# A gated cross-attention block on eight cores: context and x loaded as longer rows and earlier, the first key-bias sums taken after the first head's scores

## The chip, the cores and the metric

The kernel runs on the 8 cores of one Trainium2 chip. Each core computes one of the 8 batch elements by itself; nothing is sent between cores. The metric is the device time of the slowest core in microseconds (us). A core has TensorE (PE: matrix products and transposes into PSUM), VectorE (DVE), ScalarE (ACT), GpSimd (POOL), SyncE (SP, which here only issues transfers) and 16 DMA engines that all queues share.

## The reference

Per batch element: `x` has 256 tokens of 128 numbers, the context has 1601 keys of 128 numbers, and there are 16 heads of 64. All data are float32.

```
x = x + tanh(g_xattn) * attention(layernorm(x), ctx)     # 16 heads, softmax over all 1601 keys, no mask
x = x + tanh(g_ffn)   * ffn(layernorm(x))                # one shared and 7 routed experts of width 352, top 2
q = ln(x) Wq + bq;  k = ctx Wk + bk;  v = ctx Wv + bv;  scores = q k / 8
```

Nothing in it depends on the order of the keys, and each token of `x` is treated by itself.

## The kernel before

The kernel is written engine by engine, with semaphores between the engines; each engine runs its instructions in the order of its own program. Products are made of three passes: a value is split into a rounded part (`_hi`, on ACT, or the first part on POOL) and the rest (`_lo`, on DVE, or the second part on POOL), and `split3` multiplies first by first, then the mixed pairs.

Keys are never formed. For head n the query is multiplied by Wk (`queries`), giving `qT`, which meets the transposed context `ctxT` in `score_chunk(n, qt, c)`: for each of two query tiles `qt`, four chunks `c` of 512, 290, 512 and 288 keys, each into its own PSUM bank of `S`. The part of a score that comes from bk does not depend on the key, so it is one number for a query and a head, `cb`, which goes into the shift of the exponential. It comes from `Wq*bk` summed over a head (`q_times_bk` on POOL, `g_parts` on DVE: a reduction into `G`, a copy into the first part of `G_s`, a subtraction into the second), a product with the normalised x on PE (`q_dot_bk`, six instructions), and two DVE instructions (`c_sum`). For heads 0 and 1 that is `(0)`, for the other fourteen heads `(1)`.

The start of the program is what the change touches. SP issues the loads in the order of its program, ACT issues four more (`wq_raw` and `wk_raw` of the first pair of heads, bq, bk). PE first runs some transposes of a constant (`keep_warm`, L1205), then transposes wk, the normalised x, the biases (`brow`, L1219), the context in four groups (`transpose_ctx`, L1070; groups 0 to 2 hold 512 keys each, group 3 holds 65), and makes `qp` (`queries_pair(0)`) and `qT` (`queries(0)`), whose third pass waits for the second part of `qp` on DVE (`qp_lo(0)`, L694). Then come the scores of head 0. The row maxima of the four chunks (`chunk_maximum`, `row_maximum`) and `cb` give the shift (`exp_shift`), and ACT makes the exponentials (L538). PE starts the scores of query tile 1 when the first exponential of tile 0 is done, since they use the same banks. Between the two, PE makes the first values (`first_values(0)` in the bank PV, `first_values(1)` in QO) and transposes three more pieces of wk (`transpose_wk(1)`). The bank PV is also the one of `qT` for head 0 and of `q_dot_bk(0)`; `first_values(0)` waits until `c_sum(0)` has read it (`c0_free`), and on ACT the copy of the first values stands ahead of the first exponential.

POOL splits the weights into parts in the order in which they land. The context sits in `ctx_raw[p, t, :]`, key tile t, partition p.

Of the kernel before, what the change touches and what calls it, by code (L numbers as in the profile page):

```python
# [31 lines left out]
P = 128  # L32
# [106 lines left out]
def build(nc, x, ctx, g_xattn, g_ffn, Wq, bq, Wk, bk, Wv, bv, Wo, bo,  # L139
# [106 lines left out]

    xv = x.rearrange("(t p) d -> p t d", p=P)
    ov = out.rearrange("(t p) d -> p t d", p=P)
    flat = lambda w: w.rearrange("d h f -> d (h f)")
# [28 lines left out]
    def _(sp):  # L278
        def load_ctx(g):
            t0, m = CTX_GROUPS[g]  # L280
            if g < 3:
                sp.dma_start(ctx_raw[:, t0:t0 + m, :], ctx[t0 * P:(t0 + m) * P, :].rearrange("(t p) d -> p t d", p=P)
                             ).then_inc(ctx_loaded[g], 16)
            else:
                sp.dma_start(ctx_raw[0:KLAST, t0, :], ctx[t0 * P:SK, :]).then_inc(ctx_loaded[g], 16)
# [9 lines left out]
        sp.dma_start(x1[:, :, :], xv).then_inc(x_loaded, 16)  # L295
        load_ctx(0)
        for a in range(2):
            sp.dma_start(brow[2 * NP:2 * NP + H, a * DH:(a + 1) * DH], bv).then_inc(bias_loaded, 16)
        sp.dma_start(bk_all[:, PAIR0], bk_rows[:, PAIR0].to_broadcast([P, P])).then_inc(bk0_loaded, 16)
        load_ctx(1)  # L300
        sp.dma_start(wv_raw[:, QUAD0], flat(Wv)[:, QUAD0]).then_inc(wv0_loaded, 16)
        load_ctx(2)
        load_ctx(3)
        sp.dma_start(wq_raw[:, REST], flat(Wq)[:, REST]).then_inc(wq_loaded, 16)
# [25 lines left out]
    def _(pool):  # L330
# [22 lines left out]
        def split_weight(parts, raw, cols, done):  # L353
            two_parts(parts[:, 0, cols], parts[:, 1, cols], raw[:, cols], ones[:, 0:1].to_broadcast([P, cols.stop - cols.start]), done)
# [9 lines left out]
        pool.wait_ge(wq0_loaded, 16)  # L364
        split_weight(wq_s, wq_raw, PAIR0, wq_split)
        pool.wait_ge(bk0_loaded, 16)
        pool.wait_ge(wq_split, 1)
        q_times_bk(PAIR0)
        pool.wait_ge(wv0_loaded, 16)
        split_weight(wv_s, wv_raw, QUAD0, wv_split)  # L370
        pool.wait_ge(wq_loaded, 16)
# [279 lines left out]
    def _(dve):  # L651
# [65 lines left out]
        def g_parts(i):  # L717

            h0, h1 = C_HEADS[i]
            dve.wait_ge(g_mult, i + 1)  # L720
            dve.tensor_reduce(G[:, h0:h1], qbk[:, h0 * DH:h1 * DH].rearrange("p (h f) -> p h f", f=DH), AX.X, ALU.add).then_inc(g_step, 1)
            dve.wait_ge(g_step, 3 * i + 1)
            dve.tensor_copy(G_s[:, 0, h0:h1], G[:, h0:h1]).then_inc(g_step, 1)
            dve.wait_ge(g_step, 3 * i + 2)
            dve.tensor_tensor(G_s[:, 1, h0:h1], G[:, h0:h1], G_s[:, 0, h0:h1].bitcast(F32), ALU.subtract).then_inc(g_step, 1)
# [86 lines left out]
        last.then_inc(t_free, 1)  # L812
        g_parts(0)
        qp_lo(0)
# [5 lines left out]
        for n in range(H):  # L820
            chunk_maximum(n, 0, 0)
            if n == 0:
                ctx_lo(3)
                c_sum(0)
            else:
                den_sum(n - 1)
# [6 lines left out]
            chunk_maximum(n, 0, 3)  # L833
            row_maximum(n, 0)
            if n >= 2:
                den_gate(n - 2)
# [196 lines left out]
    def _(pe):  # L1033
# [195 lines left out]
        for n in range(H):  # L1229
            score_chunk(n, 0, 0)  # L1230
            if n == 0:
                q_dot_bk(0)
                transpose_ctx(3)
            else:
                transpose_probs(n - 1, 3)
# [6 lines left out]
            score_chunk(n, 0, 3)  # L1242
            if n == 0:
                first_values(0)
                first_values(1)
                transpose_wk(1)
            else:
                transpose_probs(n - 1, 5)
                for ticket in v_tickets(n - 1)[1]:
                    values(*ticket)  # L1250
                weighted_values(n - 1, 0)
# [148 lines left out]
```

## Time and profile before

| | us |
|---|---|
| median of 3 runs (268.08 to 269.88) | 268.38 |
| the profiled execution | 268.7 |
| its slowest core (5), first to last instruction | 266.9 |
| its fastest core (3) | 262.7 |
| PE busy on core 5 | 254.0 (95%) |
| DVE busy | 207.6 (78%) |
| ACT busy | 175.0 (66%) |
| POOL busy | 108.2 (41%) |

The time of an execution is 1.8 us more than the span of its slowest core. PE is busy in nearly all slices of the span; only in the first tenth of the span is it often idle. The cores run the same program on data of the same size, so that a difference between their spans comes from waits and clocks, not from work.

### The profile page before, as it was taken

How to read it: one execution, taken by the hardware profiler on the slowest of the kernel's cores; microseconds unless marked ns; L12 is line 12 of the kernel's file. 1: busy time of each engine (PE TensorE's matmuls, PEld its weight loads, DVE VectorE, ACT ScalarE, POOL GpSimd, SP SyncE). 2: the span in 40 equal slices, each digit the busy share in tenths (PEclk: the TensorE clock that was granted, in tenths of full speed). 3: DMA queues.
4: the chain of work that ended last, by engine and by line, in shares of the span. 5: the costliest groups of instructions: out<-in, count | busy, mean ns of one | idle time of the engine just before them, and what ended most of it. 6: DMA issues, size and time to landing. Idle time of an engine off the chain costs nothing.

```text
span 266.9 us, 5248 instructions; the slowest of 8 cores (262.7 to 266.9 us)
## 1 busy us (share of the span) xinstructions
PE 254.0 (95%) x1835; PEld 233.6 (88%) x1835; DVE 207.6 (78%) x520; ACT 175.0 (66%) x368; POOL 108.2 (41%) x118
## 2 busy tenths in 40 slices
PE   5799999999999999999999999999998999889995
PEld 4588789999999999999999999999986888889994
DVE  2357998878887988787879887878779799539975
ACT  2225776777677667776777777777775767446763
POOL 4179871333333545151518060615194427440000
PEclk9959999999999999999999999999999999999999
DMA  4696000000140020000000200000004020200000
GB/s 92 186 240 100 2 2 4 0 0 2 25 139 0 4 81 0 2 1 2 0 2 0 82 2 0 2 0 4 0 19 145 2 81 2 81 2 0 4 1 20
DMA packets 11657, 8.91 MB, mean 33 GB/s; under 512 B 1566, under 2 KB 11120, under 8 KB 11632
## 3 DMA queue, kind: packets, MB, share of 16 engines
q1 hardware_dynamic: 11312, 8.44, 12.3%
q8 instruction: 15, 0.25, 0.3%
q10 hardware_dynamic: 320, 0.14, 0.2%
q14 instruction: 10, 0.08, 0.1%
HBM read 8.45 MB, written 0.13 MB: 32 GB/s over the span
## 4 chain that ended last, share of the span: by engine, by line
PE 81%; DVE 7%; DMA 4%; ACT 3%; issue 1%; POOL 1%; SPq 1%; DVEq 0%; POOLq 0%
PE S L1039 25%; PE PV L1184 16%; PE T L1161 16%; PE QO L1039 9%; PE S L1320 4%; DMA ctx_raw<-in_ctx 4%; PE QO L1194 2%; DVE cmax L754 2%; PE T L1320 2%; PE PV L1352 2%; ACT probs L538 1%; DVE probsT L750 1%; PE QO L1352 1%; POOL w_over L413 1%; DVE dsum L772 1%
## 5 line engine op out<-in xcount | busy, mean ns | idle before, releaser
L1039 PE MATMUL S<-ctxT,qT 128*128 128x512 f32 (+2 forms) x384 | 90.5, 365 | 0.6 <-ACT probs L538 0.6
L524 ACT ACTIVATE probsT<-T 128x512 fp32r<-128x512 f32 x94 | 56.4, 601 | 44.2 <-PE T L1161 44.1
L754 DVE TENSOR_REDUCE cmax<-S 128x1 f32<-128x512 f32 (+2 forms) x128 | 70.2, 568 | 17.3 <-PE S L1039 15.7
L1039 PEld LDWEIGHTS S<-ctxT,qT 128*128 128x128 f32 x384 | 63.1, 194 | 7.2 <-ACT probs L538 0.8
L1161 PE MATMUL T<-ident,probs 128*128 128x128 f32 (+1 forms) x406 | 63.2, 275 | 2.2 <-DVE probsT L750 1.9
L425 POOL TENSOR_TENSOR vs<-vstage,ones 128x512 fp32r<-128x512 f32 (+1 forms) x24 | 23.2, 968 | 97.0 <-ACT vstage L500 97.0
L750 DVE TENSOR_TENSOR probsT<-T,probsT 128x512 fp32r<-128x512 f32 x94 | 62.3, 679 | 0.0
L538 ACT ACTIVATE probs<-S,shift 128x802 f32<-128x802 f32 x64 | 59.0, 929 | 0.5 <-DVE shift L768 0.2
L1184 PE MATMUL PV<-probsT,vs 128*128 128x256 f32 (+1 forms) x416 | 57.0, 284 | 0.1
L1161 PEld LDWEIGHTS T<-ident,probs 128*128 128x128 f32 (+1 forms) x406 | 48.5, 140 | 9.6 <-DVE probsT L750 2.6
L1184 PEld LDWEIGHTS PV<-probsT,vs 128*128 128x128 f32 (+1 forms) x416 | 51.4, 188 | 0.6 <-issue 0.3
L427 POOL TENSOR_TENSOR vs<-vstage,vs 128x512 fp32r<-128x512 f32 (+1 forms) x24 | 28.6, 1191 | 1.9
L1039 PE MATMUL QO<-wv_s,ctxT 128*128 128x256 f32 (+1 forms) x138 | 22.2, 294 | 0.0
L1039 PEld LDWEIGHTS QO<-wv_s,ctxT 128*128 128x128 f32 (+1 forms) x138 | 17.6, 184 | 0.0
L500 ACT ACTIVATE vstage<-QO 128x512 f32<-128x512 f32 (+1 forms) x24 | 13.5, 563 | 4.0 <-PE QO L1039 2.9
L789 DVE SCALAR_TENSOR_TENSOR x<-QO,rden,x 128x128 f32<-128x128 f32 x32 | 9.7, 345 | 5.5 <-PE QO L1194 5.4
L538 ACT ACTIVATION_READ_ACCUMULATOR probs<-S,shift 128x1 f32 x64 | 13.1, 205 | 0.0
L413 POOL TENSOR_TENSOR w_over<-w_raw,w_over 128x960 fp32r<-128x960 f32 x5 | 11.2, 2245 | 3.5 <-ACT w_over L609 2.5
L1194 PE MATMUL QO<-wo,o_sb 128*128 128x128 f32 x64 | 10.1, 281 | 0.7 <-ACT o_sb L543 0.7
L410 POOL TENSOR_TENSOR w_over<-w_raw,ones 128x960 fp32r<-128x960 f32 x3 | 5.4, 1785 | 12.8 <-PE QO L1039 6.9
L694 DVE SCALAR_TENSOR_TENSOR qp<-QO,bcol,qp 128x256 fp32r<-128x256 f32 x8 | 3.9, 483 | 7.7 <-ACT qp L483 7.7
L1205 PE MATMUL S<-ident 128*128 128x128 f32 x45 | 8.1, 343 | 1.7 <-POOL ident L335 1.7
(182 smaller groups left out, 308.9 us busy)
## 6 DMA issues: line engine op xcount, KB each, us to landing
w_raw<-in_L_ffn_routed_gate SPq DMA_DIRECT2D x7, 176.0 KB, 2.3
w_raw<-in_L_ffn_routed_up SPq DMA_DIRECT2D x7, 176.0 KB, 2.4
wo<-in_L_xattn_Wo SPq DMA_DIRECT2D x2, 512.0 KB, 11.9
w_raw<-in_L_ffn_routed_down SPq DMA_DIRECT2D x14, 64.0 KB, 2.2
ctx_raw<-in_ctx SPq DMA_DIRECT2D x3, 256.0 KB, 8.7
wq_raw<-in_L_xattn_Wq SPq DMA_DIRECT2D x1, 448.0 KB, 10.0
probs<-in_L_xattn_bk SPq DMA_DIRECT2D x1, 448.0 KB, 10.8
wk_raw<-in_L_xattn_Wk SPq DMA_DIRECT2D x1, 448.0 KB, 8.3
```

Of the source, the lines that this page charges most:

```text
L413: pool.tensor_tensor(w[:, 1, full], w_raw[:, k, full], w[:, 0, full].bitcast(F32), ALU.subtract)
L425: pool.tensor_tensor(part(0), raw, ones[0:n, 0:1].unsqueeze(2).to_broadcast([n, m * QH, DH]), ALU.mult).then_inc(v_step, 1)
L427: pool.tensor_tensor(part(1), raw, part(0).bitcast(F32), ALU.subtract).then_inc(v_split, 1)
L524: act.activation(probsT[:, n % 2, 0, kt:kt + 4, qt * P:(qt + 1) * P], bank.rearrange("p (m q) -> p m q", m=4), ACT.Copy).then_inc(signal, 1)
L538: act.activation(probs[:, u % 3, at:at + w], S[:, 2 * part:2 * part + 2, :].rearrange("p c n -> p (c n)")[:, 0:w], ACT.Exp, bias=shift[:, ...
L750: dve.tensor_tensor(part(1), bank.rearrange("p (m q) -> p m q", m=4), part(0).bitcast(F32), ALU.subtract).then_inc(signal, 1)
L754: dve.tensor_reduce(cmax[:, qt, c:c + 1], S[:, c, 0:CHUNKS[c][2]], AX.X, ALU.max).then_inc(chunk_max, 1)
L1039: last = pe.matmul(o, stationary(s), moving(m), start=start and i == 0, stop=stop and i == 2)
L1161: last = pe.transpose(bank[0:w, i * P:(i + 1) * P], probs[:, (2 * n + qt) % 3, kt * P:kt * P + w], ident[:, :])
L1184: last = pe.matmul(PV[:, 0:SQ], vs[0:w, q % 2, kt, a, :, :].rearrange("p s f -> p (s f)"), probsT[0:w, n % 2, s, kt, :], start=(kt == 0 an ...
L1194: last = pe.matmul(QO[:, t * D:(t + 1) * D], o_sb[:, n % 2, t * P:(t + 1) * P], wo2[:, n, :], start=True, stop=True)
L1320: last = pe.matmul(o[0:n, :], expert(e)[:, s, part * HID + at:part * HID + at + n], xnT[:, m, :], start=(i == 0), stop=(i == 2))
```

## The change

Five edits, all in the first 25 us of the program:

1. A context group of 512 keys is read as `(p t)` where it was `(t p)`: partition p then holds four consecutive keys, which is one piece of 2 KB in memory, where it held four pieces of 512 bytes. The order of the keys within a group changes with it. The last group (65 keys) is as it was.
2. `x` and the output are read and written in the same manner: two consecutive tokens, 1 KB in one piece, in a partition. The output is still stored in two transfers of 512-byte rows.
3. SP issues the four context groups directly behind x, ahead of bv, the pair-0 row of bk and the first quarter of Wv.
4. POOL splits the first quarter of Wv before it multiplies Wq by bk for pair 0.
5. `g_parts(0)` and `c_sum(0)` on DVE and `q_dot_bk(0)` on PE move behind the first four score chunks and their maxima.

```diff
-    xv = x.rearrange("(t p) d -> p t d", p=P)
-    ov = out.rearrange("(t p) d -> p t d", p=P)
+    xv = x.rearrange("(p t) d -> p t d", p=P)
+    ov = out.rearrange("(p t) d -> p t d", p=P)
@@ load_ctx
-                sp.dma_start(ctx_raw[:, t0:t0 + m, :], ctx[t0 * P:(t0 + m) * P, :].rearrange("(t p) d -> p t d", p=P)
+                sp.dma_start(ctx_raw[:, t0:t0 + m, :], ctx[t0 * P:(t0 + m) * P, :].rearrange("(p t) d -> p t d", p=P)
@@ SP
-        load_ctx(0)
+        for g in range(4):
+            load_ctx(g)
...
-        load_ctx(1)
         sp.dma_start(wv_raw[:, QUAD0], flat(Wv)[:, QUAD0]).then_inc(wv0_loaded, 16)
-        load_ctx(2)
-        load_ctx(3)
@@ POOL
+        pool.wait_ge(wv0_loaded, 16)
+        split_weight(wv_s, wv_raw, QUAD0, wv_split)
         pool.wait_ge(bk0_loaded, 16)
         pool.wait_ge(wq_split, 1)
         q_times_bk(PAIR0)
-        pool.wait_ge(wv0_loaded, 16)
-        split_weight(wv_s, wv_raw, QUAD0, wv_split)
@@ DVE
-        g_parts(0)
         qp_lo(0)
...
                 ctx_lo(3)
-                c_sum(0)
...
             row_maximum(n, 0)
+            if n == 0:
+                g_parts(0)
+                c_sum(0)
@@ PE
             score_chunk(n, 0, 0)
             if n == 0:
-                q_dot_bk(0)
                 transpose_ctx(3)
...
             score_chunk(n, 0, 3)
             if n == 0:
+                q_dot_bk(0)
                 first_values(0)
```

On DVE, from the last instruction that needs the biases to the shift of head 0, before (L721 to L725 are `g_parts`, L735 and L737 `c_sum`, L694 is `qp_lo`, L754 a chunk's maximum, L758 the row's):

```order
8 L721 TENSOR_REDUCE G<-wq_raw 128x2
9 L723 CAST G_s<-G 128x2
10 L725 TENSOR_TENSOR G_s<-G,G_s 128x2
11 L694 SCALAR_TENSOR_TENSOR qp<-QO,bcol,qp 128x256
12 L689 TENSOR_TENSOR ctxT<-T,ctxT 128x512
13 L703 TENSOR_TENSOR qT<-PV,qT 128x256
14 L689 TENSOR_TENSOR ctxT<-T,ctxT 128x512 x2
15 L754 TENSOR_REDUCE cmax<-S 128x1
16 L689 TENSOR_TENSOR ctxT<-T,ctxT 128x65
17 L735 TENSOR_SCALAR c_lo<-PV 128x2x2
18 L737 SCALAR_TENSOR_TENSOR cb<-PV,c_lo 128x2x2
19 L754 TENSOR_REDUCE cmax<-S 128x1 x3
```

The same stretch after the change, from the maxima on:

```order
14 L752 TENSOR_REDUCE cmax<-S 128x1 x3
15 L756 TENSOR_REDUCE nmax<-cmax 128x1
16 L719 TENSOR_REDUCE G<-wq_raw 128x2
17 L721 CAST G_s<-G 128x2
18 L723 TENSOR_TENSOR G_s<-G,G_s 128x2
19 L733 TENSOR_SCALAR c_lo<-PV 128x2x2
20 L735 SCALAR_TENSOR_TENSOR cb<-PV,c_lo 128x2x2
21 L766 TENSOR_SCALAR shift<-nmax,cb 128x1
```

The five instructions now stand between the row's maximum and the shift, and `qp_lo` follows the biases directly.

On PE, from the first score chunk to the first values, after the change (before, the six rows with `G_s` and `cprod` stood behind the first chunk, ahead of the transpose of `ctx_raw`):

```order
12 L1038 MATMUL S<-ctxT,qT 128x512 x3
13 L1069 MATMUL T<-ident,ctx_raw 128x65
14 L1038 MATMUL S<-ctxT,qT 128x290 x3
15 L1038 MATMUL S<-ctxT,qT 128x512 x3
16 L1038 MATMUL S<-ctxT,qT 128x288 x3
17 L1102 MATMUL PV<-G_s,xnT 128x4
18 L1103 MATMUL PV<-G_s,xnT 128x2
19 L1104 MATMUL PV<-cprod,ones 128x2
20 L1102 MATMUL PV<-G_s,xnT 128x4
21 L1103 MATMUL PV<-G_s,xnT 128x2
22 L1104 MATMUL PV<-cprod,ones 128x2
23 L1038 MATMUL PV<-wv_s,ctxT 128x256 x6
```

The products with `G_s` now stand directly ahead of the first values, and all of PE's later work is behind them.

## Rows read from the trace of the kernel before

**Rows 1.** The page's first line: the slowest core is 5, the fastest 3.

```profile
span 266.9 us, 5248 instructions; the slowest of 8 cores (262.7 to 266.9 us)
```

**Rows 2.** Core 5, PE in order of time: start, duration, idle before it in brackets.

```profile
12.78 0.38 PE L1039 MATMUL PV<-qp,wkT 64*128 64x256 f32 x1 [1.68 <-DVE qp L694]
...
14.22 1.09 PE L1070 MATMUL T<-ident,ctx_raw 128*128 128x128 f32 x4 [0.47 <-DMA ctx_raw<-in_ctx]
14.96 1.63 PE L1039 MATMUL S<-ctxT,qT 128*128 128x512 f32 x3
16.38 0.21 PE L1103 MATMUL PV<-G_s,xnT 128*128 128x4 f32 x1
...
18.05 3.01 PE L1039 MATMUL S<-ctxT,qT 128*128 128x290 f32 x9
20.90 0.87 PE L1039 MATMUL PV<-wv_s,ctxT 128*128 128x256 f32 x6
...
23.37 1.38 PE L1039 MATMUL S<-ctxT,qT 128*128 128x512 f32 x6 [0.57 <-ACT probs L538]
```

**Rows 3.** Core 3, PE in order of time.

```profile
13.13 1.41 PE L1039 MATMUL S<-ctxT,qT 128*128 128x512 f32 x3
14.38 0.17 PE L1103 MATMUL PV<-G_s,xnT 128*128 128x4 f32 x1
...
15.18 0.26 PE L1070 MATMUL T<-ident,ctx_raw 65*128 65x65 f32 x1
...
16.84 0.87 PE L1039 MATMUL PV<-wv_s,ctxT 128*128 128x256 f32 x6
...
19.31 1.36 PE L1039 MATMUL S<-ctxT,qT 128*128 128x512 f32 x6 [0.57 <-ACT probs L538]
```

**Rows 4.** Core 1, PE in order of time.

```profile
18.15 0.52 PE L1061 MATMUL T<-ident,wk_raw 128*128 128x128 f32 x3 [1.95 <-DMA wk_raw<-in_L_xattn_Wk]
18.42 2.08 PE L1039 MATMUL S<-ctxT,qT 128*128 128x512 f32 x6
```

**Rows 5.** Span and mean granted TensorE clock of core 1.

```profile
core 1: 264.4 us, clock 0.994
```

**Rows 6.** Core 5, DVE in order of time.

```profile
11.65 0.29 DVE L721 TENSOR_REDUCE G<-wq_raw 128x2 f32<-128x128 f32 x1 [2.80 <-POOL wq_raw L361]
...
12.17 0.16 DVE L725 TENSOR_TENSOR G_s<-G,G_s 128x2 fp32r<-128x2 f32 x1
...
18.92 0.16 DVE L737 SCALAR_TENSOR_TENSOR cb<-PV,c_lo 128x4 f32<-128x4 f32 x1
...
21.59 0.16 DVE L758 TENSOR_REDUCE nmax<-cmax 128x1 f32<-128x4 f32 x1
```

**Rows 7.** Core 5, POOL in order of time.

```profile
16.29 1.47 POOL L349 TENSOR_TENSOR wq_s<-wq_raw,ones 128x768 fp32r<-128x768 f32 x1
17.84 1.82 POOL L351 TENSOR_TENSOR wq_s<-wq_raw,wq_s 128x768 fp32r<-128x768 f32 x1
19.80 2.10 POOL L361 TENSOR_TENSOR wq_raw<-wq_raw,probs 128x896 f32<-128x896 f32 x1
...
36.32 1.30 POOL L427 TENSOR_TENSOR vs<-vstage,vs 128x512 fp32r<-128x512 f32 x1
37.57 1.05 POOL L425 TENSOR_TENSOR vs<-vstage,ones 128x512 fp32r<-128x512 f32 x1
```

**Rows 8.** Core 5, the chain that ended last: start, duration, what.

```profile
22.41 0.92 ACT probs L538 x2
...
36.74 0.92 DVE G_s L723
...
37.68 0.96 DVE G_s L725
```

**Rows 9.** Core 5 by half microseconds: engines' busy time; last three: clock, DMA share, GB/s.

```profile
2.50:3.00 0.50, 0.50 (x4) 0.50 (x3) 0.00 (x0) 0.17 (x1) 0.00 (x0) 1.00 0.90 255
...
14.00:14.50 0.50, 0.28 (x2) 0.31 (x3) 0.12 (x2) 0.38 (x1) 0.00 (x0) 0.53 0.97 344
```

## The prediction

> **What bounds the kernel now.** I read the spans of the cores first, then PE in order of time on the slowest core and on two others, then who stood behind each wait, and the clock. The slowest core needs 266.9 us and the fastest 262.7 [rows 1], and the difference lies wholly at the start. Take as a mark the start of query tile 1's scores for head 0. Core 5 reaches it at 23.37 and has 243.5 us left [rows 1, 2]; core 3 reaches it at 19.31 and has 243.4 left [rows 1, 3]. The reader is to see that a microsecond won or lost ahead of the mark is one won or lost at the end. The rule has a floor: core 1 is at the mark at 18.42 and still has 246.0 us to go [rows 4, 5], since it had just waited 1.95 us for wk and its first six score products take 2.08 us where the others need 1.38 or 1.36.
>
> On core 5 two waits stand ahead of the scores. PE sits idle for 1.68 us because the third pass of `queries(0)` needs `qp_lo`, which stands on DVE behind `g_parts(0)`; DVE had waited 2.80 us for POOL's product with bk [rows 2, 6]. Then PE waits 0.47 us for the third context group [rows 2]. Right behind them the granted clock falls from 1.00 to 0.53 in a half microsecond, that is from 2.4 to 1.2 GHz [rows 9]. So core 5 takes 5.94 us from the first score to the first values (14.96 to 20.90) [rows 2], and core 3, which has neither wait, 3.71 (13.13 to 16.84) [rows 3].
>
> **Edits 1 to 3, larger pieces and the context first.** The third group moves ahead of four smaller loads in SP's row and comes in a quarter of the pieces, so the 0.47 us goes; 512-byte pieces move at 255 GB/s with the engines at 0.90, large ones at 344 with 0.97 [rows 9]. The first 1.05 MB (x, the context, the first pair of Wq and Wk) would need 4.1 us at the one rate and 3.1 at the other, and either is over before PE asks for the third group. What else lands a microsecond or two sooner is Wq, and with it POOL's long splits. The price is borne by the two transfers of bv, now behind 0.8 MB of context: at 255 GB/s that is 3 us later. In no row does the biases' transpose wait, so its slack is unknown; I take zero and keep 0 to 2 us for the range. x in 1 KB pieces is worth between 0 and 0.4 us, and the output nothing, since its transfers keep their 512-byte rows.
>
> The rule that speaks against edit 1 is in the Trainium skill, "DMA: Bandwidth & Descriptors", Specifications: a DMA is at line rate from 512 bytes per piece. By it the new pieces bring no rate at all. The two rates above do not agree with that, though they are not of the same transfers; by the rule Wq would land as late as now, and only the order of the loads would help.
>
> **Edit 5, first half: `g_parts(0)` leaves the front.** The 1.68 us of PE's idle time goes, and with both waits gone the clock has no reason to fall there. I take core 3's front for the slowest core: its fourth chunk ends at 16.84, less 0.80 for `q_dot_bk(0)`, which has left (14.38 to 15.18) [rows 3], is 16.04. Core 5's was 20.90, of which 1.67 was `q_dot_bk` at the low clock (16.38 to 18.05) [rows 2]. This is a gain of 4.9 us.
>
> **Edit 5, second half: where the steps go.** Before, they were in the shade of other work: the `c_sum` pair ran while PE made scores. Now nothing covers them. PE's next instruction behind the fourth chunk waits for `G_s`, and `G_s` waits in DVE's row for the maxima of all four chunks. Step by step from 16.04:
>
> - the last maxima and the row's: 20.90 to 21.75, 0.85 [rows 2, 6];
> - reduction, copy, subtraction: 11.65 to 12.33, 0.68, with POOL idle [rows 6];
> - a toll, below: 1.2;
> - `q_dot_bk(0)` on PE: 0.80 at the high clock, 1.67 at the low one [rows 2, 3];
> - `c_sum(0)`, which frees the bank for the first values: two instructions of 0.16 with their hand-overs, 0.4 [rows 6];
> - first values, ACT's copy, the first exponential, the mark: 2.47 in both cores (20.90 to 23.37, 16.84 to 19.31) [rows 2, 3], and some 0.5 more if the first values run at the low clock.
>
> The toll: in the later `g_parts(1)` the copy takes 0.92 and the subtraction 0.96 us [rows 8], where the first two heads' need about 0.16 [rows 6]. The copy runs from 36.74 to 37.66, and POOL's instruction ends at 37.62; the subtraction runs to 38.64, and POOL's next one ends at 37.57 + 1.05 = 38.62 [rows 7, 8]. Both wait for a whole POOL instruction to end, and between them POOL has already begun another. At the new place POOL is in its long ones: 1.47, 1.82 and 2.10 us one behind the other [rows 7]. The bounds are 0 (POOL just waits for a load) and 1.82 + 2.10 = 3.9 us. I take 1.2: a half of one long instruction, and for the second a chance of one in six or so, because the step from the split to the product with bk leaves POOL a gap (19.66 to 19.80) into which the short subtraction fits.
>
> The Trainium skill has this as a rule, "SBUF — State Buffer", Who interferes with whom: a VectorE cast or a VectorE instruction with two SBUF inputs blocks fully against GpSimd, a reduction never does. The trace agrees for the copy and the subtraction. By the rule the toll is anything up to two of POOL's instructions, and the reduction and `c_sum`, which reads PSUM, pay none.
>
> PE is idle from 16.04 until `G_s` is there: 0.85 + 0.68 + 1.2 = 2.7 us. Idle stretches of 1.68 and 0.47 on core 5 were followed by the low clock [rows 2, 9], and one of 1.95 on core 1 by score products at 2.08 us [rows 4]. So I take the low clock from there on: 16.04 + 2.73 + 1.67 + 0.4 + 2.97 = 23.8 for the mark, 0.7 more for the products behind it (2.08 less 1.38), and 243.5: a span of 268.0. That is 1.1 more than 266.9; the gain of 4.9 is paid back with some interest. The profiled execution is 268.7, the median 268.38; the 1.1 on the median gives **269.5 us**.
>
> **Edit 4.** POOL splits Wv's first quarter first (a third of the width of the 1.47 and 1.82 us instructions [rows 7], so below 3.3 us for both parts), and bk's product follows. Both are done long before 16 us on every count above, so it costs nothing. If bk were as late as on core 5 now (DVE saw its product at 11.6), there are still 4 us of cover.
>
> **The rivals.**
>
> *The clock holds and the toll is small* (toll 0.5): 16.04 + 0.85 + 0.68 + 0.5 + 0.80 + 0.4 + 2.47 = 21.7, span 265.2, or 266.7 us. For it speaks that POOL may be waiting for bk or Wv just then; against it that PE is idle for over 2 us in any case.
>
> *The front gets faster than core 3's.* Core 3's early products are slow too. Were the fourth chunk over by 13.6 on every core, with the small toll and the high clock (13.6 + 5.7), the mark would be at about 19.3, as on core 3 now, or at 18.4, where wk holds it on core 1 [rows 4]: spans of 262.7 or a little less, 264.2 us. This needs all eight cores early, since the slowest counts.
>
> *Slower: the full toll.* If the copy meets the 1.82 us instruction and the subtraction the whole 2.10 us one, the toll is 3.9 instead of 1.2, 2.7 us more: 272.2. It is slower by over 1% from a toll of 2.8 us on, on the slowest core, in DVE's row between the row maximum and the shift. A bias that lands 2 us late does the same on PE, ahead of the scores.
>
> *The change does not do what it says:* no better rate. Then POOL's splits are where they are now, and the toll is drawn from the same bounds; nothing in the sum moves by more than that.
>
> **How the numbers follow.** One per cent, 2.7 us, is about what a measurement of this kernel can tell from no change. The forecast (267.5 to 271) has 0.47, the small toll 0.20, the fast front 0.15, the full toll or late bias 0.18. Faster by over 1% is the fast front with a little of the small toll, 0.18; slower is the last case, 0.19 with the edge of the forecast; within 1% is the rest, 0.63. From 265.2 to 272.0 about 0.1 is left out at each end.
>
> **What would show it.** Right: the first scores at 11 to 13 us on all cores, no wait for `qp_lo` or for context; then a PE wait of 2 to 4 us for DVE's `G_s` behind the fourth chunk, the two `G_s` instructions together at 1 us or more, each ending with one of POOL, the clock at 0.5 behind it, the mark at 22 to 25 on every core and closer together than now. Wrong: `G_s` at 0.2 us each, or a clock that stays at 1.00, or the mark before 20; on the other side a wait for `brow`, or for wk on more cores than now. The spans less the mark should stay at 243 to 245.

## The result, and the profile after

The changed kernel takes 272.08 us in the median of four executions (271.47 to 272.28), the kernel before 268.81 beside it. The ratio is **1.0115, 95% interval 1.0073 to 1.0156**: slower, by 1.1%, with an interval that reaches down to 0.7%. The forecast was 269.5, 1.1 us more than before, and most likely within 1%; the rise is 3.3 us, and the time lies at the upper end of the range (265.2 to 272.0; 1.0115 of the 268.38 that the forecast started from is 271.5). Ratios and mean spans, here and below, leave out executions in which a die or the whole run was slowed down, and the medians do not, so the two can differ by some tenths of a per cent. On the mean of the eight cores the span grows from 264.7 to 268.3 us in the two profiled executions, and 3.1 of these 3.6 us are there at the mark (20.7 before, 23.8 after).

The page's first line and two of its rows by slices (busy tenths of PE, and the granted clock, in 40 slices):

```profile
span 270.2 us, 5248 instructions; the slowest of 8 cores (266.8 to 270.2 us)
...
PE   5869999999999999999999999999998999799995
...
PEclk9997999999999999999999999999999999998888
```

Core 5, PE in order of time, as in [rows 2]:

```profile
5.72 0.48 PE L1060 MATMUL T<-ident,wk_raw 128*128 128x128 f32 x1 [1.19 <-DMA wk_raw<-in_L_xattn_Wk]
...
7.05 0.85 PE L1204 MATMUL S<-ident 128*128 128x128 f32 x3
8.76 0.28 PE L1218 MATMUL T<-ident,brow 32*128 32x32 f32 x1 [0.86 <-DMA brow<-in_L_xattn_bv]
8.97 1.01 PE L1038 MATMUL QO<-xnT,wq_s 128*128 128x256 f32 x3
...
12.34 1.97 PE L1069 MATMUL T<-ident,ctx_raw 128*128 128x128 f32 x8
13.96 1.22 PE L1038 MATMUL S<-ctxT,qT 128*128 128x512 f32 x3
...
15.04 2.06 PE L1038 MATMUL S<-ctxT,qT 128*128 128x290 f32 x9
19.13 0.24 PE L1102 MATMUL PV<-G_s,xnT 128*128 128x4 f32 x1 [2.02 <-issue]
...
20.70 1.08 PE L1038 MATMUL PV<-wv_s,ctxT 128*128 128x256 f32 x6 [0.54 <-POOL wv_s L349]
...
23.37 2.00 PE L1038 MATMUL S<-ctxT,qT 128*128 128x512 f32 x6
```

The waits for `qp_lo` and for the context [rows 2] are gone. In their place stand one for the first piece of wk (1.19 us), one for bv (0.86), and behind the fourth chunk one of 2.02 us for `G_s`, then 0.54 for `c_sum`. The view puts that last one down to POOL, whose split happens to end at 20.70, but these values need only the first quarter of Wv, split long before. The mark stands at 23.37 again: on this core one set of waits has taken the place of another. The other cores, which had few of the old waits [rows 3, 4], have the new ones (seven of eight wait for bv and for the first piece of wk, all for `G_s`), and that is the loss.

DVE and POOL around `G_s` on core 5, each in order of time, as in [rows 6, 7]:

```profile
17.81 0.16 DVE L756 TENSOR_REDUCE nmax<-cmax 128x1 f32<-128x4 f32 x1
17.88 0.27 DVE L719 TENSOR_REDUCE G<-wq_raw 128x2 f32<-128x128 f32 x1
18.19 0.65 DVE L721 CAST G_s<-G 128x2 fp32r<-128x2 f32 x1
18.87 0.16 DVE L723 TENSOR_TENSOR G_s<-G,G_s 128x2 fp32r<-128x2 f32 x1
```

```profile
17.35 1.46 POOL L347 TENSOR_TENSOR wv_s<-wv_raw,ones 128x768 fp32r<-128x768 f32 x1
18.89 1.81 POOL L349 TENSOR_TENSOR wv_s<-wv_raw,wv_s 128x768 fp32r<-128x768 f32 x1
```

The copy ends at 18.84, where POOL's first instruction ends (18.81); the subtraction begins in the gap ahead of the next one (18.81 to 18.89) and is not held up. On core 1 there was no such gap (engines mixed, in order of time):

```profile
16.55 2.07 POOL L359 TENSOR_TENSOR wq_raw<-wq_raw,probs 128x896 f32<-128x896 f32 x1
...
16.89 1.75 DVE L721 CAST G_s<-G 128x2 fp32r<-128x2 f32 x1
18.58 1.47 POOL L347 TENSOR_TENSOR wv_s<-wv_raw,ones 128x768 fp32r<-128x768 f32 x1
18.68 1.38 DVE L723 TENSOR_TENSOR G_s<-G,G_s 128x2 fp32r<-128x2 f32 x1
...
20.16 0.34 PE L1102 MATMUL PV<-G_s,xnT 128*128 128x4 f32 x1 [4.34 <-issue]
```

Both instructions last until one of POOL's ends (18.62 and 20.05), 2.8 us more than they need with POOL idle (0.33), and PE is idle for 4.34 us. Its mark is the latest, 25.76. On the other six cores the copy takes 0.27 to 0.85 us and the subtraction 0.16; the mean toll of the eight is 0.74 us. Whether the subtraction pays too is not left to chance: in the profiles of all fourteen kernels, wherever the copy took 0.20 us or more and a gap of 0.07 us or more stood behind the POOL instruction with which it ended, the subtraction took 0.16 us (39 cores); wherever POOL went straight on, as on core 1 behind its product with bk, it took 0.32 to 1.38 (12 cores).

Windows of core 5 (columns as in [rows 9]; the third from the right is the granted clock):

```profile
20.00:22.00 2.00, 1.46 (x11) 1.40 (x10) 0.60 (x3) 0.19 (x1) 1.83 (x2) 0.84 0.00 0
22.00:24.00 2.00, 2.00 (x10) 1.82 (x10) 0.85 (x2) 2.00 (x5) 1.92 (x2) 0.50 0.00 0
...
240.00:250.00 10.00, 10.00 (x80) 9.80 (x79) 9.89 (x39) 6.43 (x16) 0.00 (x0) 0.88 0.00 0
250.00:260.00 10.00, 10.00 (x78) 10.00 (x77) 7.05 (x17) 5.83 (x15) 0.00 (x0) 0.81 0.01 2
```

The fall, which begins between 21 and 22 us, follows PE's idle stretch. Core 0, idle for 1.67 us in the same place, keeps 1.00 throughout. The one from 240 us on is something else: only cores 4 and 5 have it, and they take some 2.7 us longer (246.5 and 246.8 from the mark to the end, against 243.3 to 244.6 on the other six), and no step of the change lies there. In the other three executions no two cores stand out so, and the slowest core has 270.3, 269.7 and 270.5 us all the same.

### The profile page after: what moved, and what is told of

Its sections match the earlier page's. It is cut to its first block, busy times and chain, and to the rows that moved or that the text cites. A ratio compares the mean times of both kernels' runs of the same rounds, so it can differ in the third digit from the quotient of the medians.

```text
span 270.2 us, 5248 instructions; the slowest of 8 cores (266.8 to 270.2 us)
## 1 busy us (share of the span) xinstructions
PE 256.7 (95%) x1835; PEld 236.1 (87%) x1835; DVE 208.5 (77%) x520; ACT 175.1 (65%) x368; POOL 108.0 (40%) x118
## 3 DMA queue, kind: packets, MB, share of 16 engines
q1 hardware_dynamic: 10032, 8.44, 12.6%
## 4 chain that ended last, share of the span: by engine, by line
PE 80%; DVE 6%; POOL 5%; ACT 3%; DMA 2%; issue 2%; SPq 1%; DVEq 0%; POOLq 0%
PE S L1038 23%; PE PV L1183 16%; PE T L1160 16%; PE QO L1038 9%; PE S L1319 5%; PE QO L1193 2%; PE T L1319 2%; DVE cmax L752 2%; PE PV L1351 2%; DMA wv_raw<-in_L_xattn_Wv 2%; PE QO L1351 1%; DVE probsT L748 1%; ACT probs L536 1%; POOL wv_s L349 1%; POOL wq_raw L359 1%
## 5 line engine op out<-in xcount | busy, mean ns | idle before, releaser
L1038 PEld LDWEIGHTS S<-ctxT,qT 128*128 128x128 f32 x384 | 62.2, 191 | 6.9 <-DVE ctxT L687 0.5
L1038 PE MATMUL QO<-wv_s,ctxT 128*128 128x256 f32 (+1 forms) x138 | 22.8, 300 | 0.0
L1038 PEld LDWEIGHTS QO<-wv_s,ctxT 128*128 128x128 f32 (+1 forms) x138 | 18.3, 190 | 0.0
```

Source lines behind the costliest of these rows:

```text
L1038: last = pe.matmul(o, stationary(s), moving(m), start=start and i == 0, stop=stop and i == 2)
```

## The experiments

Three theories were set against each other. **A:** the moved sums stand uncovered, and bv (with the first piece of Wk) comes late. **B** says in the first four expectations that the loads, or their larger pieces, do all the harm; later it stands for the rival named there (that the toll is most of the loss, or follows the copies). **C:** the low clock near the end does it. "Mean span" is that of all cores over the executions compared, "mark" the mean of the eight in the profiled one. The ratios are to the kernel before, run beside each set; its mean span there was 264.5 to 264.6.

| kernel | median us | ratio to before [95%] | mean span | mark |
|---|---|---|---|---|
| before | 268.8 to 269.3 | 1 | 264.6 | 20.7 |
| changed | 272.08 | 1.0115 [1.0073, 1.0156] | 268.4 | 23.8 |
| edits 1 to 3 alone | 268.64 | 0.9983 [0.9956, 1.0011] | 264.4 | 20.3 |
| edits 4 and 5 alone | 273.48 | 1.0167 [1.0126, 1.0207] | 268.4 | 24.9 |
| changed, bv first | 270.76 | 1.0043 [1.0010, 1.0075] | 265.8 | 21.0 |
| large pieces, biases first, old sums | 267.80 | 0.9957 [0.9938, 0.9975] | 263.2 | 19.1 |
| changed, POOL idle at G_s | 269.27 | 1.0011 [0.9990, 1.0033] | 266.5 | 22.8 |
| changed, g_parts ahead of the maxima | 271.52 | 1.0093 [1.0058, 1.0128] | 267.1 | 22.9 |
| before, large pieces | 268.51 | 0.9986 [0.9961, 1.0012] | 263.6 | 18.6 |
| biases first, g_parts behind the context | 271.58 | 1.0086 [1.0053, 1.0118] | 266.7 | 22.0 |
| changed, bv first, POOL idle | 269.48 | 1.0000 [0.9975, 1.0025] | 265.0 | 20.3 |
| the same, g_parts between the maxima, edit 4 undone | 266.29 | 0.9902 [0.9866, 0.9938] | 263.1 | 18.8 |
| bv first, old sums | 269.19 | 0.9989 [0.9963, 1.0014] | 264.5 | 20.6 |
| changed, bv first, small pieces | 269.98 | 1.0027 [0.9995, 1.0059] | 265.9 | 20.9 |

### The two halves by themselves

The loads alone (edits 4 and 5 undone; DVE and PE likewise back in the old places):

```diff
-        pool.wait_ge(wv0_loaded, 16)
-        split_weight(wv_s, wv_raw, QUAD0, wv_split)
         pool.wait_ge(bk0_loaded, 16)
         pool.wait_ge(wq_split, 1)
         q_times_bk(PAIR0)
+        pool.wait_ge(wv0_loaded, 16)
+        split_weight(wv_s, wv_raw, QUAD0, wv_split)
```

> Edits 1 to 3 alone (larger pieces, context next to x); the sums of the first two heads and POOL's order stay as before the change. Theory A (the sums are uncovered at their new place, and bv and the first pieces of Wk land later): the biases' transpose still waits 0.8 to 2 us, but the chain from the fourth chunk to the mark (start of query tile 1's scores) is 2.5 us again, so the mark comes at 20 to 21.5 on all cores where the changed kernel has 22.7 to 25.8, and the time is 266.5 to 268.5 us, 0 to 1% below the kernel before. Theory B (the loads do all the harm): as the changed kernel, about 272. Theory C (the start is not the cause, the low clock near the end is): about 272 too, with the mark early.

The moves alone (the old layout and SP's old order on the changed kernel):

```diff
-ctx[t0 * P:(t0 + m) * P, :].rearrange("(p t) d -> p t d", p=P)
+ctx[t0 * P:(t0 + m) * P, :].rearrange("(t p) d -> p t d", p=P)
```

> Edits 4 and 5 alone (POOL's order, the sums behind the fourth chunk); the loads stay as before the change. Theory A: the front is as in the kernel before without the wait for the second part of the first query product, first scores at 10.5 to 14 us, no wait for the biases; behind the fourth chunk PE waits 2 us or more for the sums of Wq times bk. The mark at 22 to 24, time 269.5 to 271.5. Theory B (the loads do the harm): 266 to 268. Theory C: about 272.

The loads alone change nothing that can be measured (268.64, a little above the range of A; the marks spread from 17.6 to 23.1 where A had 20 to 21.5); the moves alone cost all of it (mean span 268.4, as with both) and more than A had, 273.5 against at most 271.5. That the loads come out at zero is a balance, as the next runs show: the early context gains and the late bv takes it back. That the loads do the harm is ruled out as a whole, and so is C: the moves are just as slow without any low clock between 30 and 260 us. With the old loads the toll is larger, 1.5 us on the mean; two cores have the copy at 1.74 or 1.75 and the subtraction at 1.38.

### bv, and the row of bk

On the changed kernel, SP issues bv ahead of the context:

```diff
         sp.dma_start(x1[:, :, :], xv).then_inc(x_loaded, 16)
+        for a in range(2):
+            sp.dma_start(brow[2 * NP:2 * NP + H, a * DH:(a + 1) * DH], bv).then_inc(bias_loaded, 16)
         for g in range(4):
             load_ctx(g)
-        for a in range(2):
-            sp.dma_start(brow[2 * NP:2 * NP + H, a * DH:(a + 1) * DH], bv).then_inc(bias_loaded, 16)
```

> The changed kernel with the two transfers of bv ahead of the context again. Theory A: the wait for the biases (0.4 to 2.2 us in seven of eight cores) goes and with it 0.8 to 1.5 us: 270.6 to 271.3. If what is late is the first pieces of Wk and the low clock that follows, the wait only changes its place and the time stays within 0.5 us of 272.1. Theory C: 272.

The first scores now stand at 9.84 to 10.24 us on all eight cores (12.6 to 15.1 in the changed kernel). Core 2, PE:

```profile
6.45 0.49 PE L1204 MATMUL S<-ident 128*128 128x128 f32 x3
6.87 0.24 PE L1218 MATMUL T<-ident,brow 32*128 32x32 f32 x1
7.18 0.76 PE L1038 MATMUL QO<-xnT,wq_s 128*128 128x256 f32 x3
...
9.40 1.09 PE L1069 MATMUL T<-ident,ctx_raw 128*128 128x128 f32 x8
10.24 0.95 PE L1038 MATMUL S<-ctxT,qT 128*128 128x512 f32 x3
...
17.39 0.34 PE L1102 MATMUL PV<-G_s,xnT 128*128 128x4 f32 x1 [3.94 <-issue]
```

Against core 5 above this is 3.7 us, in two parts: the biases' transpose 1.9 us earlier (8.76 to 6.87), and from there to the scores 3.4 us instead of 5.2, since every product in between is faster: eight context transposes 1.09 against 1.97. The granted clock reads 1.00 in both; the slower lengths stand where the longer idle stretches are. The wait for the first piece of wk has gone too, so this run does not part bv from wk. The span gains 2.6 us on the mean, more than the 0.8 to 1.5 expected. The rest goes into the wait for `G_s`, here 3.94 us: with an early front DVE waits for POOL's product with bk (2.10 us on this core, 0.84 on one other), and on four others the copy or the subtraction lasts until a long split ends (tolls of 1.15 to 1.59).

The biases first, on the loads-only kernel: SP issues x, bv, the pair-0 row of bk, then the context.

```diff
+        [bv, as above]
+        sp.dma_start(bk_all[:, PAIR0], bk_rows[:, PAIR0].to_broadcast([P, P])).then_inc(bk0_loaded, 16)
         for g in range(4):
             load_ctx(g)
```

> A candidate: larger pieces; SP issues x, bv, the first row of bk and then the whole context; the sums stay where they were before the change. Theory A: no wait for the biases, none for the product with bk (it lands before 7 us), none for context, the sums covered. First scores at 10.5 to 13.5, the mark at 18.5 to 20.5, where Wk holds it; time 264.5 to 266.5. Theory B (larger pieces harm by themselves, since they crowd the first pieces of Wk): 268 to 270. Theory C: 270 or more.

It beats both kernels, by 0.4% on the one before, but not by as much as A had (264.5 to 266.5): its first scores spread from 10.2 to 15.6 us. Windows of core 3 there, and below of core 2 with bv first:

```profile
4.00:5.00 1.00, 1.00 (x7) 0.98 (x5) 0.24 (x2) 0.40 (x2) 0.65 (x1) 1.00 1.14 28
5.00:6.00 1.00, 0.81 (x3) 0.18 (x1) 0.90 (x3) 0.05 (x1) 0.88 (x3) 1.00 0.34 76
6.00:7.00 1.00, 0.89 (x5) 0.61 (x4) 0.24 (x2) 0.38 (x1) 0.00 (x0) 1.00 0.80 129
```

```profile
4.00:5.00 1.00, 1.00 (x7) 0.98 (x5) 0.42 (x4) 0.31 (x2) 0.46 (x1) 1.00 0.68 133
5.00:6.00 1.00, 0.53 (x3) 0.14 (x1) 0.71 (x2) 0.05 (x1) 0.92 (x3) 1.00 0.74 268
6.00:7.00 1.00, 0.80 (x6) 0.55 (x5) 0.43 (x2) 0.35 (x1) 0.15 (x1) 1.00 0.80 229
```

With the row of bk (512 bytes in memory, read once for each of 128 partitions, on all cores) ahead of the context, the engines are about as busy over the three microseconds and move 28 to 129 GB/s instead of 133 to 268. What is behind it on either queue comes late: `brow` waited 3.42 us for bk on core 3, the context 2.69 us on core 6.

### The toll

On the changed kernel, POOL doesn't begin its product for the other heads until `G_s` is made:

```diff
         pool.wait_ge(bk_loaded, 16)
         pool.wait_ge(wq_split, 3)
+        pool.wait_ge(g_step, 3)
         q_times_bk(REST)
```

> The changed kernel with one wait more: POOL starts the product of Wq with bk for the other heads (2.1 us) only when G_s of the first heads is there, so that POOL is idle while DVE makes it. Theory A (the five uncovered steps cost by their own lengths, and the toll of the shared port is a small part): both G_s instructions drop to 0.17 and 0.16 us on every core; that is 0.7 us less on the mean of the eight cores (their sums in the changed kernel: 0.43, 3.13, 0.85, 0.74, 1.01, 0.81, 0.76, 0.81 us against 0.33) and 2.8 on core 1; PE still waits 1.4 to 1.6 us behind the fourth chunk; mean span 267.7 against 268.4, the time 270.5 to 271.5, ratio to before 1.006 to 1.010. Theory B (the toll is most of the loss): mean span 265.5 or less, the time at or below 269. Rival: the product that starts late makes POOL's later work late, and nothing is won (272 or more).

Core 5, engines mixed:

```profile
17.97 0.28 DVE L720 TENSOR_REDUCE G<-wq_raw 128x2 f32<-128x128 f32 x1
18.28 0.17 DVE L722 CAST G_s<-G 128x2 fp32r<-128x2 f32 x1
...
18.48 0.16 DVE L724 TENSOR_TENSOR G_s<-G,G_s 128x2 fp32r<-128x2 f32 x1
...
18.75 0.24 PE L1103 MATMUL PV<-G_s,xnT 128*128 128x4 f32 x1 [1.53 <-issue]
...
18.82 2.08 POOL L359 TENSOR_TENSOR wq_raw<-wq_raw,probs 128x896 f32<-128x896 f32 x1 [3.64 <-DVE G_s L724]
```

On seven of eight cores the pair is back at 0.17 and 0.16, with PE's wait at 1.53 to 1.58. On core 7 the copy meets a split that POOL had begun earlier and takes 1.08. One added wait wins back 1.9 us of mean span, half of the loss, where A expected 0.7 and B nearly 3. The marks come down by 1.0 (23.8 to 22.8), of which 0.63 is toll (0.74 to 0.11 on the mean). The other 0.9 us of span is explained by no trace. All cores of the profiled execution now lie within 1.3 us, 265.8 to 267.1, so the slowest gains more than the mean.

Then `g_parts(0)` back ahead of the maxima, on the changed kernel:

```diff
         ctx_lo(2)
+        g_parts(0)
...
             if n == 0:
-                g_parts(0)
                 c_sum(0)
```

> The changed kernel with g_parts(0) on DVE back ahead of the score maxima (behind the context's second parts), q_dot_bk and c_sum left behind the fourth chunk. Theory A: PE no longer waits for G_s (2.0 us on most cores, 4.3 on core 1), and with no idle stretch there the clock stays up for the products behind it; what stays uncovered is q_dot_bk and c_sum, 1.3 to 1.5 us ahead of the first values. Mean span 265.8 to 266.4, time 269 to 270, ratio to before 1.000 to 1.006. Theory B (the copies run into POOL wherever they stand and PE waits for them there): no gain, 271 to 272.

Ratio 1.0093: A missed here. Core 2, engines mixed:

```profile
15.66 1.55 DVE L721 CAST G_s<-G 128x2 fp32r<-128x2 f32 x1
17.15 1.47 POOL L347 TENSOR_TENSOR wv_s<-wv_raw,ones 128x768 fp32r<-128x768 f32 x1
17.25 1.38 DVE L723 TENSOR_TENSOR G_s<-G,G_s 128x2 fp32r<-128x2 f32 x1
...
19.42 0.40 PE L1038 MATMUL S<-ctxT,qT 128*128 128x288 f32 x1 [2.98 <-DVE ctxT L687]
```

POOL is in its long instructions here too, and what is now held behind the copy is the second part of the last context keys, which the fourth chunk needs. PE waits 0.6 to 3.2 us there instead. The toll follows the copy to this place as well; what decides it is whether POOL is idle, not whether PE has work.

### The candidate that ran into the toll

The biases first, with `g_parts(0)` behind the third context group instead of ahead of `qp_lo`:

```diff
-        g_parts(0)
         qp_lo(0)
...
         ctx_lo(2)
+        g_parts(0)
```

> A candidate: larger pieces, SP's order x, bv, first bk row, context (as in the run with the biases first), q_dot_bk and c_sum where the kernel before has them, and g_parts(0) on DVE behind the context's third group instead of ahead of qp_lo. It takes away the wait of qp_lo for POOL's product (1.68 us on core 5 before) without uncovering anything: G_s is needed by PE right behind the first score chunk, 0.9 to 1.6 us later. The run with the biases first had no wait for qp_lo in its trace, so this gives 0 to 0.5 us on it: 267.3 to 267.8, ratio 0.994 to 0.996. Rival: PE now waits for G_s behind the first chunk on each core by 0.3 us or more, and it is the slower of the two (268.1).

It is slower than its parent (1.0086 against 0.9957). At the old place `G_s` takes 0.17 and 0.16 us on all eight cores, as POOL waits for loads then; 4 us later the copy takes 1.4 to 1.7 on four cores, on a fifth core the subtraction takes 1.38, and PE waits 1.5 to 2.9 us for `G_s`, as the rival had it. Only a part of that is the toll: core 6 pays 0.13 us and still waits 1.49, since the two second parts of the context stand ahead of `g_parts(0)` on DVE. The new place itself was too late for PE.

### The size of the pieces

The kernel before with edits 1 and 2 alone:

```diff
-x.rearrange("(t p) d -> p t d", p=P)
+x.rearrange("(p t) d -> p t d", p=P)
...
-ctx[t0 * P:(t0 + m) * P, :].rearrange("(t p) d -> p t d", p=P)
+ctx[t0 * P:(t0 + m) * P, :].rearrange("(p t) d -> p t d", p=P)
```

> The kernel before with edits 1 and 2 alone: the context in 2 KB pieces, x in 1 KB pieces, the loads in their old order. Edits 1 to 3 together gave a ratio of 0.998. If the two halves of that cancel (pieces help, bv behind the context costs 1 to 1.8 us at brow), this one is faster: no wait for brow, fewer and shorter waits for the context (0.4 to 2.2 us on half of the cores before), mean span 263.6 to 264.0, time 267.5 to 268.3, ratio 0.995 to 0.998. Rival, by which a 512-byte piece is at line rate: 1.000, and the context waits stay.

The interval of the ratio includes 1, so the time misses what was expected by a little, while the mean span (263.6), the missing waits for the context and for `brow` are as expected. The mean span is 0.8 us shorter than that of the kernel before beside it, but five of eight cores now wait for the first piece of wk, which two did before; core 5 was one of them and waits longer (1.29 before):

```profile
6.19 0.48 PE L1061 MATMUL T<-ident,wk_raw 128*128 128x128 f32 x1 [1.66 <-DMA wk_raw<-in_L_xattn_Wk]
```

The same wait stands on seven cores of the changed kernel, all eight with POOL idle, none with bv first. (Waits over 0.3 us are counted.) Of the fourteen profiles, the five in which a context group in large pieces comes directly behind x have it on four to eight cores, the other nine on none to two.

The changed kernel with bv first, and the pieces small again:

```diff
-ctx[t0 * P:(t0 + m) * P, :].rearrange("(p t) d -> p t d", p=P)
+ctx[t0 * P:(t0 + m) * P, :].rearrange("(t p) d -> p t d", p=P)
```

> The changed kernel with bv first, and the context and x in 512-byte pieces again: nothing but the size of the pieces differs from the run with bv first (mean span 265.8, time 270.8, first scores at 9.8 to 10.2). If 512-byte pieces move at the lower rate that the kernel before shows (255 against 344 GB/s), the context's 0.8 MB needs 0.8 us more, and what stands behind it comes that much later: first scores at 10 to 11, some waits for the context, mean span 266 to 266.8. By the rival, that a piece of 512 bytes is at line rate, nothing changes.

Mean span 265.9 against 265.8, first scores from 10.0 us on, seven of eight cores at 10.8 or before. None waits over 0.3 us for the context. With bv first the size of the pieces is worth nothing that these runs can measure; what makes the front short is the order: bv, then the context, then the row of bk.

### The rest put together

The kernel before with large pieces and SP's order x, bv, context, bk row, Wv (the layout as above):

```diff
+        [bv, as above]
+        for g in range(4):
+            load_ctx(g)
-        load_ctx(0)
-        [bv]
         sp.dma_start(bk_all[:, PAIR0], bk_rows[:, PAIR0].to_broadcast([P, P])).then_inc(bk0_loaded, 16)
-        load_ctx(1)
         sp.dma_start(wv_raw[:, QUAD0], flat(Wv)[:, QUAD0]).then_inc(wv0_loaded, 16)
-        load_ctx(2)
-        load_ctx(3)
```

> The kernel before with the new pieces and SP's order x, bv, context, bk row, Wv: edits 1 to 3 with bv ahead, the sums where they were, so that g_parts(0) stands ahead of qp_lo. It differs from the loads-only run (0.998) by bv, which costs that one 1.0 to 1.8 us at brow. If bv were all, the mean span is 262.5 to 263 and the time 266.5. But bk's row now comes behind the context, at 9 to 12 us, and qp_lo (at 8.2 on the run with bv first) waits for it through g_parts: 1 to 3 us. I expect that: a PE wait for qp_lo on most cores, mean span 264 to 265, time 268 to 269, ratio 0.997 to 1.002.

As expected (269.2, mean span 264.5). PE waits for `qp_lo` on all eight cores, 0.5 to 4.4 us, since the row of bk is behind the context now and `g_parts(0)` ahead of `qp_lo`. So the good order of the loads and the old place of the sums exclude each other; the move answers to something real.

The changed kernel with bv first and POOL held until `G_s` is made, from ahead of its first long split on:

```diff
         split_weight(wq_s, wq_raw, slice(P, 2 * P), wq_split)
+        pool.wait_ge(g_step, 3)
         split_weight(wq_s, wq_raw, slice(2 * P, H * DH), wq_split)
```

> The changed kernel with both suspects taken away: bv ahead of the context (as in the earlier run, whose first scores stood at 9.8 to 10.2 on all cores), and POOL idle from its first short splits until G_s of the first heads is there. Theory (the loss is the late bv plus the toll of the shared port): G_s at 0.17 and 0.16 on every core, PE's wait behind the fourth chunk 1.5 us, the mark at 18.5 to 19.5 wherever bk and Wv are there in time, mean span 263.5 to 264.2 against 265.8 with bv first alone and 266.5 with POOL idle alone, time 267 to 267.8, ratio 0.992 to 0.996. Rival: POOL's splits come 1 to 3 us later and PE waits for wq or wk further on, or the product with bk comes late (one core of eight waited 2.1 us for it): mean 265 or more, no better than bv first alone.

The toll goes (0.79 us on the mean with bv first, 0.02 here) and the mean span falls by the same 0.8, to 265.0. That is 0.8 above the expectation, and the time misses it too (1.0000 where 0.992 to 0.996 was expected): with both suspects gone, 3.4 of the 3.8 us of mean span are back, but the moved steps still stand uncovered. PE still waits 1.5 us for five steps on DVE, core 3 even 4.35 since the product with bk is late, and behind that PE's products are slow on most cores (first values at 1.5 to 1.6 us where 0.87 is the fast length in [rows 2]).

Last, on top of that, `g_parts(0)` between the second and third maximum and POOL's product ahead of the split of Wv:

```diff
-        pool.wait_ge(wv0_loaded, 16)
-        split_weight(wv_s, wv_raw, QUAD0, wv_split)
         pool.wait_ge(bk0_loaded, 16)
         pool.wait_ge(wq_split, 1)
         q_times_bk(PAIR0)
+        pool.wait_ge(wv0_loaded, 16)
+        split_weight(wv_s, wv_raw, QUAD0, wv_split)
...
+            if n == 0:
+                g_parts(0)
             chunk_maximum(n, 0, 2)
             chunk_maximum(n, 0, 3)
             row_maximum(n, 0)
             if n == 0:
-                g_parts(0)
                 c_sum(0)
```

> A candidate from the findings. As the run above, with POOL's product with bk back ahead of the split of Wv, and g_parts(0) on DVE between the second and the third chunk's maximum, where scores cover it; q_dot_bk and c_sum stay behind the fourth chunk. PE then has no wait behind the fourth chunk (13.3 us): q_dot_bk 0.8, c_sum 0.5, first values at 14.7, the mark at 17.2 to 18, or at 18 to 18.5 where wk's rest is late. Mean span 262 to 262.8, time 265.5 to 266.5, ratio 0.988 to 0.992. Rival: the product with bk or the copy (0.6 to 0.7 us behind POOL's split of Wv) holds the maxima, and it is 267 or more, no better than the run with the biases first (267.8).

It is the fastest, **0.9902 (0.9866 to 0.9938)** of the kernel before and 2.1% below the changed one, and the time is in the expected range (the mean span, 263.1, is 0.3 above). The interval of the run with the biases first begins where this one ends. Core 0, engines mixed:

```profile
13.07 0.17 DVE L722 CAST G_s<-G 128x2 fp32r<-128x2 f32 x1
13.27 0.16 DVE L724 TENSOR_TENSOR G_s<-G,G_s 128x2 fp32r<-128x2 f32 x1
...
13.54 0.24 PE L1104 MATMUL PV<-G_s,xnT 128*128 128x4 f32 x1 [0.34 <-issue]
...
15.10 0.36 PE L1040 MATMUL PV<-wv_s,ctxT 128*128 128x256 f32 x1 [0.54 <-DVE cb L736]
```

PE's wait behind the fourth chunk is 0.34 us here and on six others (0.77 on core 3), 1.2 less than in the run above. The mean mark comes down by 1.6 and the mean span by 1.9; which of the two moves, POOL's or DVE's, has what share was not run. Two cores wait again for wk's rest (1.0 and 1.4 us) and two for bk at `brow` (0.5 and 0.7); that is what is late next.

## Why the prediction was right or wrong

The waits that the sum was made of came: the old ones went, and `G_s` stood uncovered behind the fourth chunk, with a toll. So did two things that the prediction had listed as signs of being wrong, a wait for `brow` and a wait for wk on more cores than before (seven, two before), and of its signs of being right the first scores at 11 to 13 us and the two `G_s` instructions at 1 us together (on six of eight cores they took less) did not show. The most likely case (within 1%) was not what came. On core 5, forecast and trace:

| step | forecast | core 5 | all cores |
|---|---|---|---|
| wait for `brow` | 0 (0 to 2) | 0.86 | 0.81 to 2.15 for bv on seven |
| first scores | 13.13, "11 to 13" | 13.96 | 12.6 to 15.1 |
| fourth chunk over | 16.04 | 17.10 | 15.8 to 18.5 |
| PE's wait for `G_s` | 2.73, of it toll 1.2 | 2.02, toll 0.48 | 1.67 to 4.34, toll 0.10 to 2.80 |
| `q_dot_bk` | 1.67 | 1.02 | 1.0 to 1.8 |
| `c_sum` | 0.4 | 0.55 | 0.54 to 0.55 |
| first values to mark | 2.97 | 2.67 | 2.5 to 3.2 |
| mark | 23.8 | 23.37 | 22.7 to 25.8 |
| low clock behind it | 0.7 | 0.6 | 0 to 1.0 |
| the rest | 243.5 | 246.2 | 243.3 to 246.4 |

That core 5's mark was met within 0.4 us is luck: the fourth chunk was over 1.1 us late, and the wait for `G_s` and `q_dot_bk` were 1.4 us shorter than forecast.

**The spread of the cores: left out.** The sum gives 268.0 us, and the mean of the eight cores is 268.4. But the time goes by the slowest, and that one lies 1.4 to 1.9 us above the mean in each of the four executions (2.2 in the profile before). The prediction expected the cores close together at a mark near its own; it put this term at nothing, and most of the distance between 268.0 and the 269.7 to 270.5 of the slowest cores is this.

**bv behind the context: mis-sized.** "I take zero and keep 0 to 2 us" was the term that was most off. It measured 0.8 to 2.15 us of wait for bv on seven cores. Together with the slower products that follow it, and with the late first piece of wk (up to 1.2 us, in no term at all), which went when bv was put first, it is 2.6 us of mean span. All but one of the waits lay inside the 0 to 2 us; but no row showed slack for bv, so nothing supported zero.

**The front.** The two old waits went, as forecast. Core 3's front was taken as it was [rows 3]; it came 0.8 us later on core 5 and up to 1.9 on others, behind the waits for wk and bv.

**The toll.** The mechanism and both bounds held: core 1 paid 2.8 us, core 0 0.1. The 1.2 was too much for seven cores (0.1 to 0.7) and too little for core 1. The subtraction slipped into a gap of POOL's on seven of eight cores, where five in six had been put on it, but for another reason than the one given: the gap named was the one between a split and the product with bk, and only core 7 met it; six cores met the one between the two parts of a split, which the working did not count. That seven cores paid little was a matter of where POOL stood: with other loads the mean is 1.5. Holding POOL back showed that the toll can be taken away.

The Trainium skill, "SBUF — State Buffer", Who interferes with whom, states that a VectorE cast can block against GpSimd, that an instruction with two SBUF inputs contends with a GpSimd instruction that reads SBUF, and that on this chip a reduction never does. The traces agree: with POOL's state the copy ranges from 0.17 to 1.76 us and the subtraction from 0.16 to 1.93, while the reduction of `G` for the same two heads stays at 0.27 to 0.29.

**The clock.** `q_dot_bk` ran at 1.02 us, near its high-clock length, so the 0.87 that was put on it was not due on core 5; the fall came 2 us later (0.84 at 20 to 22 us, 0.50 at 22 to 24) and met the values and the first scores of tile 1 (2.00 us against the 1.38 of [rows 2]). Core 1, idle for 4.34 us, did take 1.8 for `q_dot_bk`; core 0 never left 1.00, which the prediction had only in a rival.

**Edit 4** cost nothing on PE, as said. POOL's product was there before `G_s` was wanted on all cores; with bv first it no longer is on one or two. The fastest run has this edit undone.

**The pieces.** The sum took 0 to 0.4 for x and only the 0.47 of the third group for the context, which was right; the 3.1 against 4.1 us for the first megabyte had no effect. In the Trainium skill, "DMA: Bandwidth & Descriptors", Specifications, a piece of 512 bytes is at line rate; the run with small pieces agrees (mean span 265.9 against 265.8), and the two rates of [rows 9] were, as the prediction warned, of different transfers.

**The rivals.** The fast front (264.2) needed all cores early: the run with bv first has it, and then pays at `G_s`. The full toll or late bias (272.2) is what the time came out as, but by neither alone at full size: the late bias on seven cores, and on one a toll of 2.8 of the 3.9. It had been given 0.18; either of the two moves the slowest of eight cores, so it deserved more. The clock that holds came on core 0 alone.

What is left open: why holding POOL back wins 1.9 us of mean span where the profiled toll falls by 0.63, and what lowers the clock of a pair of cores near the end.

## What to carry to other kernels

Before a small instruction is moved off the critical path, ask what the engine that can hold it up does at the new time: at the old place the copy cost 0.17 us while POOL was waiting for a load, at three later places up to 1.7 or 1.8, and the next instruction paid again where POOL left no gap. A load moved back is free only if a row shows slack at its reader; putting two transfers of 4 KB back ahead of 0.8 MB won 2.6 us of mean span. And where the time is the slowest of eight cores, take a price that differs from core to core (a toll, an arrival) near its upper end: here the slowest core lay 1.4 to 1.9 us above the mean.

## What the runs showed of the hardware

- A row of 512 bytes read once for each of 128 partitions, on all eight cores: the engines are 0.34 to 1.14 busy and move 28 to 129 GB/s, against 133 to 268 with the context in that place. PE waited up to 3.4 us for the transfers behind it, on both queues.
- PE's products can be slower behind waits even where the granted clock reads 1.00: three transposes of the constant 0.49 or 0.85 us, eight of the context 1.09 or 1.97. Between core 5 of the changed kernel and core 2 with bv first, this is 1.8 us of the front, and the earlier biases 1.9.
- A small DVE instruction behind one that lasted until a POOL instruction ended was not held up where POOL left a gap of 0.07 us or more (0.16 us on 39 cores), and was where it left none (0.32 to 1.38 on 12).
- The clock has a stretch at 0.81 to 0.88 near the end on two neighbouring cores at once, with PE busy throughout: cores 4 and 5 of the changed kernel, cores 6 and 7 of the fastest one, whose rests are 249.2 and 248.7 us. Core 6 there:

```profile
230.00:240.00 10.00, 9.44 (x71) 9.19 (x70) 5.73 (x20) 5.61 (x13) 2.85 (x3) 0.81 0.01 2
240.00:250.00 10.00, 10.00 (x78) 10.00 (x77) 8.51 (x30) 6.18 (x15) 0.00 (x0) 0.81 0.01 2
```

No run tells what sets it off. None of the other twelve profiles, the kernel before among them, goes below 0.97 on any core between 30 and 260 us.
